# The last 128 rows of a relational layer's weights, composed on VectorE instead of TensorE

**Trace summary.** The page is one execution under the profiler, slowest core; times in us unless marked ns, Lnnn a source line. Parts: engine busy times, 40 slices in busy tenths (PEclk is TensorE's granted clock), DMA queues, the critical chain, the costliest instruction groups (busy, mean ns, idle before and its releaser), DMA issues.

```text
span 495.7 us, 6651 instructions
## 1 busy us (share of the span) xinstructions
PE 468.4 (94%) x2230; PEld 300.2 (61%) x2231; DVE 293.3 (59%) x571; ACT 195.0 (39%) x349; POOL 102.1 (21%) x116
## 2 busy tenths in 40 slices
PE   7989869999999999999999999997899999999995
PEld 2434334544554545975776685664666688788884
DVE  5877769899889899475012679775213115441323
ACT  1778763444335443373135123664232014242000
POOL 0000556667666630000000330000000060000000
PEclk9999989999999999999999999999899999999999
DMA  8959797778777763999788799669987450200011
GB/s 250 425 208 374 299 374 222 242 241 268 243 260 244 260 198 149 402 345 358 314 337 331 285 325 350 262 262 391 383 340 283 184 171 1 85 1 1 21 44 44
DMA packets 29206, 121.20 MB, mean 245 GB/s; under 512 B 4282, under 2 KB 7306, under 8 KB 24686
## 3 DMA queue, kind: packets, MB, share of 16 engines
q1 hardware_dynamic: 17518, 92.33, 48.8%
q0 software_dynamic: 7856, 24.91, 16.4%
q10 hardware_dynamic: 3792, 3.43, 2.3%
HBM read 113.85 MB, written 6.82 MB: 243 GB/s over the span
## 4 chain that ended last, share of the span: by engine, by line
PE 77%; DMA 13%; DVE 4%; issue 2%; ACT 1%; DVEq 1%; SPq 0%
PE ps L1375 16%; PE ps L1270 13%; DMA basis<-in_basis 13%; PE ps L1430 12%; PE ps L1235 10%; PE ps L1468 9%; PE ps L1316 5%; PE ps L1317 4%; PE ps L1413 3%; PE ps L1201 1%; PE ps L1260 1%; DVE X L897 1%; PE ps L1213 1%; PE ps L1444 1%; ACT CT L641 1%
## 5 line engine op out<-in xcount | busy, mean ns | idle before, releaser
L1270 PE MATMUL ps<-X 128*128 128x512 f32 x158 | 74.8, 615 | 0.2 <-DVE x L954 0.2
L668 ACT ACTIVATE rhi<-x 128x512 fp32r<-128x512 f32 x79 | 47.2, 631 | 69.1 <-DVE x L954 69.1
L1235 PE MATMUL ps<-basis,sel 128*32 128x512 f32 x496 | 58.5, 604 | 6.4 <-DMA basis<-in_basis 6.4
L608 POOL DMA_DIRECT2D X<-w_layer x32 | 16.8, 653 | 207.2 <-DMA w_layer<-ev 207.2
L599 POOL DMA_INDIRECT X<-u_rows,esrc x40 | 43.3, 1082 | 76.6 <-DMA u_rows<-X 52.2
L961 DVE SCALAR_TENSOR_TENSOR rlo<-x,rhi 128x512 fp32r<-128x512 f32 x79 | 50.7, 684 | 2.1 <-ACT rhi L668 2.1
L1468 PE MATMUL ps<-Xr,CT_r 128*128 128x512 f32 x200 | 47.0, 389 | 0.0
L1270 PEld LDWEIGHTS ps<-X 128*128 128x128 f32 x158 | 29.1, 195 | 28.9 <-issue 28.3
L599 POOL DMA_INDIRECT x_sb<-u_rows,esrc x39 | 40.9, 1048 | 17.8 <-DVE x L954 11.4
L1468 PEld LDWEIGHTS ps<-Xr,CT_r 128*128 128x128 f32 x200 | 37.5, 188 | 7.8
L1106 DVE SCALAR_TENSOR_TENSOR Xr<-ps,gate,Xr 128x512 fp32r<-128x512 f32 x20 | 14.9, 750 | 45.2 <-ACT Xr L765 45.2
(11 more groups left out here) (219 smaller groups left out, 741.5 us busy)
## 6 DMA issues: line engine op xcount, KB each, us to landing
basis<-in_basis SPq DMA_DIRECT2D x29, 2048.0 KB, 7.4
X<-in_eaT SPq DMA_DIRECT2D x20, 256.0 KB, 3.4
basis<-in_basis SPq DMA_DIRECT2D x8, 512.0 KB, 5.4
X<-w_layer POOLq DMA_DIRECT2D x32, 128.0 KB, 3.1
w_layer<-ev SPq DMA_DIRECT2D x13, 256.0 KB, 10.8
X<-in_WhhT SPq DMA_DIRECT2D x3, 1024.0 KB, 13.5
basis_apart<-in_basis SPq DMA_DIRECT2D x1, 2048.0 KB, 18.9
X<-in_WihT SPq DMA_DIRECT2D x2, 1024.0 KB, 10.4
```

What stands on the lines that cost most here:

```text
L668: nc.scalar.activation(rhi[:, u % 2, s], pre[:, s], ACT.Relu).then_inc(hi_ready, 1)
L1235: mm = pe.matmul(bank[32 * g:32 * g + 32], sel[:, layer, s], held[:, g, s2], start=(s == 0), stop=(s == 3), tile_position=(0, 32 * g))
L1270: pe.matmul(ps[:, EA_BANKS[s]], eaT[:, u % 2, s * P:(s + 1) * P], W1bT, start=True, stop=True).then_inc(ea_done, 1)
```

**Old kernel.**

| what | value |
|---|---|
| median of 3 runs | 495.01 us (494.52 to 497.95) |
| the profiled execution: its own time | 497.49 us |
| the profiled execution: its span | 495.7 us |
| mean granted clock of TensorE | 0.991 |
| TensorE matmuls busy | 468.4 us (94%) |
| VectorE busy | 293.3 us (59%), 571 instructions |
| ScalarE busy | 195.0 us (39%) |
| GpSimd busy | 102.1 us (21%) |
| chain that ended last | PE 77%, DMA 13%, DVE 4% |
| TensorE idle, ended by a load of bases | 6.4 us |
| HBM read | 113.85 MB |

**Reference program.**

```python
def rgcn_gate_layer(x, row, col, edge_type, basis, att, gate_w, root, bias):
    # x (625, 512), basis (30, 512, 512), att (2, 30), 10000 edges
    w = jnp.einsum('rb,bio->rio', att, basis)
    x_j = x[col]
    msgs = []
    for r in range(2):
        gate = jax.nn.sigmoid(x_j @ gate_w[r, :, 0])
        msgs.append(gate[:, None] * x_j @ w[r])
    msg = jnp.where((edge_type == 0)[:, None], msgs[0], msgs[1])
    agg = jax.ops.segment_sum(msg, row, num_segments=x.shape[0])
    return agg + x @ root + bias

h = jax.nn.relu(rgcn_gate_layer(x, row, col, edge_type, basis1, att1, gate_w1, root1, bias1))
out = rgcn_gate_layer(h, row, col, edge_type, basis2, att2, gate_w2, root2, bias2)
```

**Modification.** The second layer keeps six composing tiles on TensorE, which cover rows 0 to 383 of its weights. Its rows 384 to 511 are summed by VectorE in 60 multiply-adds of 128x512, one for each of 30 bases and 2 relations. The first 14 bases come by GpSimd's queue through a ring of three buffers in `x_sb`; the other 16 go into the two slots of `basis` after the sixth tile, in two loads. The sums are kept in `x_sb`, from base 14 on in `w_raw`. `MIX_AFTER` says after which job VectorE does how many. Of the composing jobs among the M jobs the one after ("M", 0, 3, 0) goes, and of those among the out jobs the only one. The factors come by one more load of 128 x 30 x 2 elements, broadcast. The added rows are split into high and low halves by themselves. Declarations of semaphores are left out of the diff.

```diff
...
-W_AFTER_M = ((1, 1), (1, 4), (0, 3))
+TILES = (WT, WT - 2)
+KEPT = TILES[1] * BLK * ROWS
+RING_BASES = 14
+RINGS = 3
+SLOT_BASES = QTR * 2
+MIX_AFTER = {("M", 0, 0, 1): 2, ("M", 0, 1, 1): 2, ("M", 0, 2, 1): 2, ("M", 0, 3, 1): 2, ("M", 0, 4, 1): 2,
+             ("M", 0, 0, 0): 3, ("M", 0, 1, 0): 3, ("M", 0, 2, 0): 4, ("M", 0, 3, 0): 4, ("M", 0, 4, 0): 16,
+             ("out", 0, 0): 8, ("out", 0, 1): 7, ("out", 0, 2): 5}
+assert sum(MIX_AFTER.values()) == BASES * REL and RING_BASES + 2 * SLOT_BASES == BASES
+W_AFTER_M = ((1, 1), (1, 4))
+W_PARTS = 10
+BLOCK_SPLIT_AT = {("out", 0, 3): 1, ("out", 0, 4): 0}
...
-    composed = [("w", layer, tile) for layer in range(2) for tile in range(WT)][EARLY:]
+    composed = [("w", layer, tile) for layer in range(2) for tile in range(TILES[layer])][EARLY:]
...
         iota_r = sb("iota_r", [P, RN // 2], F32R)
+        att_all = sb("att_all", [P, BASES, REL])
...
+        ring = [x_sb[:, i] for i in range(RINGS)]
+        slot_bases = basis[:].rearrange("p a g s o -> p (a g s) o")
+        early_mix = [x_sb[:, RINGS + r] for r in range(REL)]
+        late_mix = [w_raw[:, r, KT - 1] for r in range(REL)]
...
-            blocks = t["basis"][layer].rearrange("b (c w n) o -> (b c) w (n o)", c=BLK, w=WT)
-            return blocks[group * OVER * BLK:group * OVER * BLK + P, tile]
+            if layer == 0:
+                blocks = t["basis"][0].rearrange("b (c w n) o -> (b c) w (n o)", c=BLK, w=WT)
+                return blocks[group * OVER * BLK:group * OVER * BLK + P, tile]
+            blocks = t["basis"][1][group * OVER:group * OVER + GROUP, 0:KEPT].rearrange(
+                "b (c w n) o -> b c w (n o)", c=BLK, w=TILES[1])
+            return blocks[:, :, tile]
...
                     for _ in range(2):
-                        if nb < 2 * WT * 2:
+                        if nb < 2 * (WT + TILES[1]):
...
                     sp.dma_start(t["w"][layer][tile][:, 0], ev[:, tile % 2]).then_inc(w_out[tile % 2], 16)
+                    if (layer, tile) == (1, TILES[1] - 1):
+                        for i in range(SLOTS):
+                            b = RING_BASES + i * SLOT_BASES
+                            if i == 0:
+                                sp.wait_ge(basis_used, WT + TILES[1])
+                            sp.dma_start(slot_bases[:, i * SLOT_BASES:(i + 1) * SLOT_BASES],
+                                         t["basis"][1][b:b + SLOT_BASES, KEPT:H].rearrange("b p o -> p b o")
+                                         ).then_inc(slot_in[i], 16)
...
-                src = t["w"][layer].rearrange("w (g r k c s) h o -> r k c h (w g) s o", g=4, r=REL, k=KT, c=2)
-                for k in range(KT):
-                    for c in range(2):
-                        nc.gpsimd.dma_start(w_raw[64 * c:64 * c + 64, r, k], src[r, k, c, 0]).then_inc(w_in[r], 16)
+                src = t["w"][layer].rearrange("w (g r c s) h o -> r c h (w g) s o", g=4, r=REL, c=BLK)
+                size = TILES[layer] * ROWS
+                for c in range(BLK):
+                    at = c * size
+                    while at < (c + 1) * size:
+                        end = min((c + 1) * size, (at // P + 1) * P)
+                        tiles = slice((at - c * size) // 2, (end - c * size) // 2)
+                        first = at % P
+                        nc.gpsimd.dma_start(w_raw[first:first + end - at, r, at // P], src[r, c, 0, tiles]
+                                            ).then_inc(w_in[r], 16)
+                        at = end
+            one_each = t["att"].rearrange("(b c) l r -> c l b r", c=QTR)
+            nc.gpsimd.dma_start(att_all[:], one_each[0:1, 1].broadcast_to([P, BASES, REL])).then_inc(att_all_in, 16)
...
                 for q in range(2):
-                    pool.wait_ge(w_out[q], 16 * (layer + 1) * WT // 2)
+                    pool.wait_ge(w_out[q], 16 * (WT + layer * TILES[1]) // 2)
...
                     load_w(layer, r)
+                if layer == 0:
+                    pool.wait_ge(x1_ready, NT)
+                    for b in range(RING_BASES):
+                        if b >= RINGS:
+                            pool.wait_ge(mixed, REL * (b - RINGS + 1))
+                        nc.gpsimd.dma_start(ring[b % RINGS], t["basis"][1][b, KEPT:H]).then_inc(ring_in[b % RINGS], 16)
...
-                act.wait_ge(w_in[r], 16 * 2 * KT * (layer + 1))
-                nc.scalar.copy(w_hi[:, r], w_raw[:, r]).then_inc(w_hi_ready, 1)
+                act.wait_ge(w_in[r], 16 * (2 * KT, 2 * KT + W_PARTS)[layer])
+                ks = slice(0, KT - layer)
+                nc.scalar.copy(w_hi[:, r, ks], w_raw[:, r, ks]).then_inc(w_hi_ready, 1)
+            def split_block(r):
+                act.wait_ge(mixed, BASES * REL)
+                nc.scalar.copy(w_hi[:, r, KT - 1], late_mix[r]).then_inc(block_hi_ready, 1)
...
                     elif kind == "out":
+                        act.wait_ge(mixed, REL * (RING_BASES + 1))
...
                     split_w(*W_SPLIT_AT[name])
+                if name in BLOCK_SPLIT_AT:
+                    split_block(BLOCK_SPLIT_AT[name])
...
                 dve.wait_ge(w_hi_ready, 2 * layer + (2, 1)[r])
-                dve.tensor_tensor(w_lo[:, r], w_raw[:, r], w_hi[:, r].bitcast(F32), ALU.subtract).then_inc(w_ready, 1)
+                ks = slice(0, KT - layer)
+                dve.tensor_tensor(w_lo[:, r, ks], w_raw[:, r, ks], w_hi[:, r, ks].bitcast(F32), ALU.subtract
+                                  ).then_inc(w_ready, 1)
+            mixes = [0]
+            def mix_block(times):
+                for _ in range(times):
+                    n = mixes[0]
+                    mixes[0] += 1
+                    b, r = n // REL, 1 - n % REL
+                    if b < RING_BASES:
+                        dve.wait_ge(ring_in[b % RINGS], 16 * (b // RINGS + 1))
+                        rows_of, sums_of, into = ring[b % RINGS], early_mix[r], early_mix[r]
+                    else:
+                        i = b - RING_BASES
+                        dve.wait_ge(slot_in[i // SLOT_BASES], 16)
+                        rows_of, sums_of, into = slot_bases[:, i], late_mix[r], late_mix[r]
+                        if i == 0:
+                            full(dve, ("M", 0, NT - 1, 0))
+                            sums_of = early_mix[r]
+                    if n >= REL:
+                        dve.wait_ge(mixed, n - REL + 1)
+                    if b == 0:
+                        dve.wait_ge(att_all_in, 16)
+                        ins = dve.tensor_scalar(into, rows_of, att_all[:, b, r:r + 1], None, ALU.mult)
+                    else:
+                        ins = nc.vector.scalar_tensor_tensor(out=into, in0=rows_of, scalar=att_all[:, b, r:r + 1],
+                                                             in1=sums_of, op0=ALU.mult, op1=ALU.add)
+                    ins.then_inc(mixed, 1)
+            def split_block(r):
+                dve.wait_ge(block_hi_ready, (2, 1)[r])
+                dve.tensor_tensor(w_lo[:, r, KT - 1], late_mix[r], w_hi[:, r, KT - 1].bitcast(F32), ALU.subtract
+                                  ).then_inc(block_ready, 1)
...
                     split_w(*W_SPLIT_AT[name])
+                if name in BLOCK_SPLIT_AT:
+                    split_block(BLOCK_SPLIT_AT[name])
...
                     gate_products(1, name[2])
+                mix_block(MIX_AFTER.get(name, 0))
...
                         pe.wait_ge(w_ready, 2 * layer + (2, 1)[r])
+                        if layer == 1:
+                            pe.wait_ge(block_ready, (2, 1)[r])
...
```

More of the change, by code:

```diff
@@ L369, in gnn_kernel @@
         w_out = [sem("w_out0"), sem("w_out1")]
+        att_all_in = sem("att_all_in")
+        ring_in = [sem(f"ring_in{i}") for i in range(RINGS)]
+        slot_in = [sem(f"slot_in{i}") for i in range(SLOTS)]
+        mixed = sem("mixed")
+        block_hi_ready = sem("block_hi_ready")
+        block_ready = sem("block_ready")
         u_out = sem("u_out")
```

**Effect.** The edit cost 7.5% of the run time.

| | before | after |
|---|---|---|
| median | 496.43 us (10 runs, 494.52 to 499.67) | 533.65 us (10 runs, 532.24 to 535.88) |
| ratio | | 1.075, 95% interval 1.0723 to 1.0777: slower |
| span of the profiled execution | 495.7 us | 533.0 us |
| mean granted clock of TensorE | 0.991 | 0.945 |
| TensorE matmuls busy | 468.4 us | 476.1 us |

What follows compares the result with a forecast made beforehand. The prediction took TensorE to bound the kernel and summed 495.0 - 7.1 (two tiles gone) + 1.3 (mixes) + 1.9 (ring loads) = 491.1 us, stated as 491.2. Range 488.0 to 496.0 us.

Steps and rivals of the forecast that it cites:

- The loads of the six tiles that stay cost what they did: Second layer's remaining composing tiles: no term for their loads; only said the bytes read stay nearly the same.
- Two tiles, 7.1 us saved: Second layer's seventh and eighth composing tiles, 3.57 us each on the chain of waits, go: 7.1 us less.
- Two mixes ahead of the low halves of x's transpose, 1.3 us: Before the low halves at 353.78 us that TensorE awaits, two VectorE mixes of 0.69 us add some 1.3 us.
- Ring loads delay the bases by 1.9 us: First three ring loads, 0.75 MB at 408 GB/s, delay bases TensorE already waits for by 1.9 us.
- No wait at the end of the mixing: Mixing ends at 414 to 421 us; TensorE wants the weights at 418.5 us or later; no wait taken.
- No wait on the way there: After the last first-layer product: 35 us of mixes, gate products and splits, with no term for a TensorE wait.
- The sum without the loads' pattern: Whole kernel: 495.0 - 7.1 + 1.3 + 1.9 = 491.1 us, given as 491.2.
- The strongest way to a slower kernel: Ring loads about 1 us late for each of 14 bases, 11 us wait, about 501 us; slower by over 1%: 0.13.

**Why the prediction was wrong.**

The main cause of the 37 us is one line of addressing. For the second layer the change reads each 2 MB load as 16 bases x 8 blocks of 16 KB; the kernel before read 128 evenly spaced blocks. In this 16 x 8 form (slowest dimension first) a 16 KB packet, one contiguous piece, takes 1220 ns in place of 611, a load lands after 17.2 us in place of 7.2, and TensorE idles 34.9 us for bases in place of 6.4. With the old addressing put back alone the kernel took 494.1 us (0.9943 of the kernel before, 0.9918 to 0.9968); with a 16 x 8 pattern put alone into the kernel before it took 551.6 us against 496.8 (one execution).

Point by point:

- **The loads of the six tiles that stay cost what they did: wrong, the step that failed.** The prediction has no term for them, with only "the bytes read stay nearly the same" for a reason. The bytes did stay (112.83 MB against 113.85), but in windows with a DMA share of 0.94 to 1.01 the rate was 215 to 238 GB/s, where the kernel before had moved 408 at 1.01. The diff showed a new pattern for these loads, and they were judged by size alone.
- **What that does to TensorE.** Its total idle time grew by 29.6 us (533.0 - 476.1 against 495.7 - 468.4) and its busy time by 7.7, although two tiles of 3.57 us are gone; together that is the 37.3 us of the spans. The loads' own part is the difference to the run with the old addressing, which does the same matmuls: idle time 56.9 us against 28.7, busy time 476.1 against 463.2, so 28.2 us of idle time and 12.9 us of slower matmuls. With the latter goes the clock: its mean is 0.945 in the changed kernel and 0.988 with the old addressing. In four windows of 10 us with long idle stretches or right behind one it was 0.50, 0.55, 0.77 and 0.83; 0.50 is the lower of its two levels (1.2 GHz), the others mix it with 2.4 GHz. The profiled execution of the changed kernel has the lowest mean clock of all executions of that kernel (the others 0.954 to 0.965), so the 12.9 us may be a little high.
- **Two tiles, 7.1 us saved: right.** With the old addressing both are gone from the chain of waits, and that kernel is 2.7 us faster than the kernel before after all that was added.
- **Two mixes ahead of the low halves of x's transpose, 1.3 us: right.** With the old addressing TensorE waited 2.8 us there, 1.4 before. The stretch at the lower clock moved rather than grew, which was not foreseen: ahead of this wait half a tile and 12 products took 4.9 us instead of 6.5, behind it 24 products took 7.3 instead of 5.7.
- **Ring loads delay the bases by 1.9 us: wrong.** No such delay shows. With the old addressing the wait for bases was 5.7 us in all against 6.4, and the longest 2.8 against 2.7.
- **No wait at the end of the mixing: right. No wait on the way there: wrong.** With the old addressing the mixed rows that TensorE takes first were ready 1.7 us before it wanted them (420.1 against 421.8). But at the last first-layer product TensorE waited 1.8 us, since VectorE had waited for ring bases (0.99 and 1.67 us) while the two 2 MB slot loads were under way, and the root product behind the wait took 4.3 us instead of 2.8, at a granted clock of 0.62 (388 to 392 us). That is about 3.4 us where 1.9 had been put at another place.
- **The sum without the loads' pattern: a gain of 3.9 us was forecast, 2.7 was measured** (494.1 against 496.8 us). From the single terms, -7.1 + 1.4 + 1.8 + 1.6 is -2.3 us, and the stretch that the ring and the mixing can touch, from the tile at about 331 us to the second layer's products, got 2.4 us shorter (93.98 to 91.61). So the idea without the new addressing is worth about half a per cent here.
- **The strongest way to a slower kernel** named late ring loads. In the changed kernel the first mix did wait 10.8 us for its base, but with the ring in place and the loads addressed as before the kernel was not slower. The loads that were at fault were the old ones in a new form.

What makes 16 x 8 slow is settled as far as this: not the third dimension (128 x 2 pieces took 495.6 us, 64 x 2 blocks 495.0, 32 x 4 blocks 494.9), not the 96 KB between blocks (merged, 493.4 us), not the time to issue (0.54 us for the fast and the slow three-dimensional patterns). Every 16 x 8 pattern was slow, with 1024, 1040 and 784 KB from one of the 16 to the next (533.7, 532.2 and 534.4 us), and no other pattern was. One rival is left: the fast three-dimensional patterns had 128, 264 and 528 KB between their groups, so that a group distance of 784 KB and more went only with 16 x 8. No run has 16 x 8 at a short distance or another form at a long one; what the three slow runs rule out is a cause tied to just 1 MB.

**What to carry to other kernels.**

A load's time is a matter of its pattern as much as of its bytes: when a diff touches the addressing of a large load, ask first whether the pattern still merges to 128 rows, and if not, how many its slowest dimension counts. A full DMA share with half the GB/s at the same packet size was the mark of such a load here; compare the time of one packet before looking for contention. In this kernel, bound by TensorE, the slow loads were paid twice, by idle time and by slower matmuls at a lower clock behind it (28.2 us and 12.9 us).

**What the runs showed of the hardware.**

- A 2 MB load from HBM to 128 partitions in 16 KB pieces: 611 to 612 ns a piece for patterns of 128, 64 x 2 and 32 x 4, 1220 to 1244 ns for 16 x 8, with the 16 groups 784, 1024 or 1040 KB apart. 128 x 2 pieces of 8 KB took 309 ns each.
- A tile load whose pattern has three dimensions took the sync engine 0.54 us to issue, one with two dimensions 0.33 us. What that costs is small at most: with 128 x 2, 64 x 2 and 32 x 4 the kernel took 494.9 to 495.6 us (one execution each, on other chips), with the merged pattern of before 494.1.
- Behind four of the five long waits for loads TensorE's 16 composing matmuls took 3.64 to 3.68 us at a granted clock of 0.50; behind the other they took 1.97 us at 1.00.
